# Graph stage of a fused four-layer graph network: the judgement's load ahead of the last product's low parts, and that product's matmuls split around the count and the degrees

## The chip, the cores and the metric

One Trainium2 chip, all 8 of its cores. The input of 64 batch entries is shared out, 8 to a core; each core computes the whole graph of the first layer for itself, and the cores exchange nothing. The time of a run is that of its slowest core, in microseconds of device time. A core has five engines that run their own instruction streams and meet at semaphores: TensorE (PE, matmuls), VectorE (DVE), ScalarE (ACT), GpSimd (POOL) and SyncE (SP, which issues the transfers here). The rows also show PEld (TensorE's weight loads) and DVEq (VectorE's instruction queue, for instructions that it handles itself).

## The reference, cut to what matters

```
# layer 0: a graph over the 512 features, from cosine similarity
x_norm = xn / max(norm(xn), 1e-12)                 # xn: [512, 64, 128]
mean_sim = einsum('nbl,mbl->nm', x_norm, x_norm) / B
_, idx = top_k(mean_sim, k + 1);  mask = the k = 153 best of each row, without itself
A = where(mask, mean_sim, 0)
deg = A.sum(axis=0);  dinv = where(deg > 0, rsqrt(deg), 0)
An = dinv[:, None] * A * dinv[None, :]
xw = einsum('nbl,lo->nbo', xn, adj)
x = layernorm(x + (einsum('sd,sbl->dbl', An, xw) + bias0))
# layers 1 and 2: x = layernorm(x + (W^T x + bias)), W = adj * adj
# layer 3: two attention-like kernels from the products W_lang^T W_lang and W_grav^T W_grav,
#          values through W_V and W_O (one product M = W_V^T W_O), then layernorm
```

Nearly every matmul of two f32 matrices is made of three f16 ones: each operand is split into a high part (its f16 rounding) and a low part (the rest), and high x high, high x low and low x high are summed in PSUM.

## The kernel before, in words

P is 128, T is 4 (tiles of 128 in the 512 features), G is 4 (batch entries in a group), and a core's own 8 entries are two groups, g = 0 and 1.

The kernel has three stretches. To about 119 us the similarity of all 64 entries is accumulated on TensorE. Then VectorE looks for the 153rd largest value of each of the 512 rows (row tiles t = 0 to 3) by counting above a moving bound, ending with `pick_out`, `judge`, `keep`, `gather` and `add_kept`. From about 160 us the four layers of the core's own entries run. Every engine's order is written out by hand; there is no scheduler.

The change lies in the seam between the second and third stretch. The names there:

- `judge` (L1453, L1455) sets `found` where a row's threshold is sure, and gives `found_done`. `count_found` (L563 on TensorE) sums it over the partitions by a matmul with ones; `gather` (L1461, L1463) turns the sum into an integer, `found_int`.
- `add_kept(3)` (L1423) adds the last row tile to `a_sum`, the column sums of the graph.
- `repair` loads `found_int` into a register (L1468) and branches (L1469): if any row was not found, a full search runs (it is skipped for these inputs). Then it gives `a_done` (L1473). `degrees` (L588 on TensorE, four products of a 128x128 f32 tile with a column of ones) waits for it.
- VectorE's chain of ten small operations `dcol` (L1564 to L1579) computes the inverse roots of the degrees, with one square root on ScalarE (L1136) in the middle. `spread_degrees` (L596) spreads them over the partitions on TensorE. `normalised_graph(t)` (L1586) makes row tile t of An in f32, ScalarE rounds it (`an_hi`, L1141), and VectorE and GpSimd make the low parts (`graph_low`, L1591, L2078).
- `product(k, d, ...)` computes row tile d of a product of two weight matrices, T steps e of three matmuls of 512 columns (L477 to L479). k = 2 is M. ScalarE takes the high part (`product_hi`, L991) and VectorE the low part (`m_rest(d)`, L1541, which gives `prod_used`). `product(2, 1)` is accumulated in bank 3 and `product(2, 2)` in bank 4.
- `xw(g, b)` is the product of entry b of group g with adj; ScalarE takes the high part (L1019), VectorE the low one (`xw_rest`, L1547, `xwlo_done`).
- `spread_first((0, 1))` (L629, L630, L635) is the first multiplication with An. It waits for `prod_used` of `m_rest(1)`, for `xwlo_done` of the entries 0 and 1, and for `an_hi` tile by tile.

Of the kernel before, what the change touches and what calls it, by code (L numbers as in the profile page):

```python
# [10 lines left out]
def gnn_kernel(nc, x, x_own, adj, bias0, bias1, bias2, w_lang, w_grav, w_v, w_o_turned, gate_logit, log_sigma, out):  # L11
# [3 lines left out]
    T = N // P  # L15
# [25 lines left out]
    with ctx:  # L41
# [431 lines left out]
        def _(eng):  # L473
            def product3(dst, a_hi, a_lo, b_hi, b_lo, start, stop):


                eng.matmul(dst, a_hi, b_hi, start=start, stop=False)  # L477
                eng.matmul(dst, a_hi, b_lo, start=False, stop=False)  # L478
                return eng.matmul(dst, a_lo, b_hi, start=False, stop=stop)  # L479
# [80 lines left out]
            def count_found():  # L560

                eng.wait_ge(found_done, 1)
                eng.matmul(FOUND_BANK[:, 0:T], ones[:, :], found[:, :], start=True, stop=True).then_inc(found_counted, 1)  # L563

            def product(k, d, triangle, some=range(T)):

                a, b = ((0, 0), (1, 1), (2, 3))[k]
                n = T * k + d
                eng.wait_ge(w_hi, T * (b + 1))
                eng.wait_ge(w_lo, T * (b + 1))  # L570
                if PB <= n <= 2 * T:
                    eng.wait_ge(prod_used, n - PB + 1)
                if n == 2 * T + 3:

                    eng.wait_ge(xwlo_done, NG * G)
                dst = PROD_BANK[n % PB] if n < 2 * T else M_BANK[d]
                c, r = slice(d * P, (d + 1) * P), slice(d * P if triangle else 0, N)
                for e in some:
                    last = product3(dst[:, r], w_parts[a][0][:, e, c], w_parts[a][1][:, e, c],
                                    w_parts[b][0][:, e, r], w_parts[b][1][:, e, r], start=(e == 0), stop=(e == T - 1))  # L580
                if T - 1 in some:
                    last.then_inc(prod_done, 1)

            def degrees():

                eng.wait_ge(a_done, 1)
                for t in range(T):
                    last = eng.matmul(DEG_BANK[:, t:t + 1], a_sum[:, t * P:(t + 1) * P], ones[:, 0:1],  # L588
                                      start=True, stop=True)
                last.then_inc(dg_done, 1)  # L590

            def spread_degrees():

                eng.wait_ge(dg_link, DG_LINKS - 1)
                for t in range(T):
                    last = eng.transpose(bank[5][:, t * P:(t + 1) * P], dcol[:, 4, t:t + 1].to_broadcast([P, P]),  # L596
                                         ident[:, :])
                last.then_inc(db_done, 1)

            def xw(g, b):  # L600

                n = G * g + b
                eng.wait_ge(xhi_done, n + 1)
                eng.wait_ge(xlo_done, n + 1)

                if n >= len(XW_BANK):
                    eng.wait_ge(xwlo_done, n - len(XW_BANK) + 1)
                for t in range(T):
                    c = slice(t * P, (t + 1) * P)
                    last = product3(XW_BANK[n % len(XW_BANK)][:, c], x_hi[g][:, b, c], x_lo[g][:, b, c],  # L610
                                    adj_hi[:, :], adj_lo[:, :], start=True, stop=True)
                last.then_inc(pe_xw, 1)
# [179 lines left out]
            xw(0, 0)  # L792
            xw(0, 1)
            xw(0, 2)
            count_found()
            product(2, 1, triangle=False)
            degrees()
            product(2, 2, triangle=False, some=range(2))
            spread_degrees()
            product(2, 2, triangle=False, some=range(2, T))  # L800

            eng.wait_ge(prod_used, 2 * T + 2)
            spread_first((0, 1))
# [449 lines left out]
        def _(eng):  # L1253
# [84 lines left out]
            def ready(t):  # L1338

                eng.wait_ge(search_link, last[t])  # L1340
# [85 lines left out]
            def search_fully():  # L1426

                def after(ins):
                    eng.drain()
                    eng.memset(held[:, 2:3], 0.0)  # L1430

                with eng.Fori(0, TOP_ROUNDS):
                    for t in range(T):
                        after(eng.max(top8[:, t, :], work[:, t, :]))
                        after(eng.match_replace(out=work[:, t, :], in_to_replace=top8[:, t, :], in_values=work[:, t, :],
                                                imm_value=NEG))
                for t in range(T):
                    after(eng.max(top8[:, t, :], work[:, t, :]))
                    after(eng.memset(top8[:, t, TOP_REST:8], NEG))
                    after(eng.match_replace(out=work[:, t, :], in_to_replace=top8[:, t, :], in_values=work[:, t, :],  # L1440
                                            imm_value=NEG))
                    after(eng.scalar_tensor_tensor(out=a_sb[:, t, :], in0=work[:, t, :], scalar=NEG, in1=s_sb[:, t, :],
                                                   op0=ALU.is_equal, op1=ALU.mult))
                after(eng.tensor_tensor(a_sum[:, :], a_sb[:, 0, :], a_sb[:, 1, :], ALU.add))
                for t in range(2, T):
                    after(eng.tensor_tensor(a_sum[:, :], a_sum[:, :], a_sb[:, t, :], ALU.add))
# [18 lines left out]
            def repair():  # L1465

                ready("judge")
                rows_found = eng.value_load(found_int[0:1, 0:1], min_val=0, max_val=P * T)  # L1468
                with eng.If(rows_found < P * T):  # L1469
                    ready("sum")  # L1470
                    search_fully()
                ready("sum")
                eng.sem_inc(a_done, 1)  # L1473
# [64 lines left out]
            def m_rest(d):  # L1538

                eng.wait_ge(mhi_done, d + 1)  # L1540
                eng.scalar_tensor_tensor(out=m_lo[:, d, :], in0=M_BANK[d][:, :], scalar=M_SCALE,  # L1541
                                         in1=m_hi[:, d, :], op0=ALU.mult, op1=ALU.subtract).then_inc(prod_used, 1)

            def xw_rest(g, b):
                n = G * g + b
                eng.wait_ge(xwhi_done, n + 1)
                eng.scalar_tensor_tensor(out=xw_lo[g][:, b, :], in0=XW_BANK[n % len(XW_BANK)][:, :],  # L1547
                                         scalar=XW_SCALE / ADJ_SCALE, in1=xw_hi[g][:, b, :], op0=ALU.mult, op1=ALU.subtract).then_inc(xwlo_done, 1)

            m_rest(0)  # L1550
            repair()
            m_rest(1)
            xw_rest(0, 0)
            xw_rest(0, 1)

            k = [0]

# [26 lines left out]
            def normalised_graph(t):  # L1584

                eng.scalar_tensor_tensor(out=an_f[:, t, :], in0=a_sb[:, t, :], scalar=dcol[:, 5, t:t + 1],  # L1586
                                         in1=bank[5][:, :], op0=ALU.mult, op1=ALU.mult).then_inc(anf_done, 1)

            def graph_low(t):
                eng.wait_ge(anhi_done, t + 1)  # L1590
                eng.tensor_tensor(an_lo[:, t, :], an_f[:, t, :], an_hi[:, t, :], ALU.subtract).then_inc(an_low_dve, 1)  # L1591

            eng.wait_ge(db_done, 1)
            normalised_graph(0)
            normalised_graph(1)
            normalised_graph(2)
            normalised_graph(3)
# [533 lines left out]
```

## Time and profile before

| | |
|---|---|
| median of 3 runs | 308.86 us (308.4 to 309.04) |
| the profiled execution | 308.81 us |
| its slowest core (core 6), first to last instruction | 307.1 us |
| spans of the 8 cores | 303.5 to 307.1 us |
| TensorE matmul busy, core 6 | 268.3 us (87%), 2076 instructions |
| VectorE busy | 234.6 us (76%) |
| ScalarE busy | 175.2 us (57%) |
| GpSimd busy | 141.6 us (46%) |
| mean granted TensorE clock, core 6 | 0.967 of full speed |

The profile page holds one execution on its slowest core; the span is what the core's instructions cover, and 1.7 us of the time lie around it. Busy shares are averages over stretches with different limits. What the change is worth is read from the seam, at 157 to 177 us of the span.

### The profile page before, as it was taken

To read this page: it belongs to the slowest core of one execution; us is meant where nothing else is said; L and a number is where in the kernel's file an instruction comes from. 1 tells how busy PE (TensorE), PEld (TensorE's weight loads), DVE (VectorE), ACT (ScalarE), POOL (GpSimd) and SP (SyncE) were. 2 spreads that over 40 slices of the span, in tenths; PEclk is the share of its full clock that TensorE was granted. 3 is DMA by queue.
4 is the path that set the end of the run, shared out by engine and by line. 5 is a ranking of instruction groups with operands and counts; after the bars stand their busy time and mean duration, and the time that the engine had idled before them with its cause. 6 is when DMAs were issued, how large, how long until landed. Compare 5 with 4: busy or idle time off the path is not lost.

```text
span 307.1 us, 5717 instructions; the slowest of 8 cores (303.5 to 307.1 us)
## 1 busy us (share of the span) xinstructions
PE 268.3 (87%) x2076; PEld 176.5 (57%) x2076; DVE 234.6 (76%) x581; ACT 175.2 (57%) x372; POOL 141.6 (46%) x186
## 2 busy tenths in 40 slices
PE   0398999999999999999977999879699997899980
PEld 0266777777777789996644454335236563556430
DVE  0889999999999626999994958858826466665874
ACT  3557757766775874016972477697716434244273
POOL 2556776876687799415920742443100212101421
PEclk9999999999999999999998999997989997999995
DMA  7979544544550330052000000000000000000033
GB/s 236 313 216 333 213 139 159 226 164 143 175 221 11 139 139 2 2 205 74 0 3 1 0 2 0 0 3 0 1 0 2 0 2 0 0 2 0 2 130 145
DMA packets 7581, 26.14 MB, mean 85 GB/s; under 512 B 896, under 2 KB 1024, under 8 KB 5632
## 3 DMA queue, kind: packets, MB, share of 16 engines
q1 hardware_dynamic: 7552, 25.76, 24.1%
q8 instruction: 17, 0.28, 0.4%
q14 instruction: 12, 0.10, 0.1%
HBM read 23.66 MB, written 2.10 MB: 84 GB/s over the span
## 4 chain that ended last, share of the span: by engine, by line
PE 51%; DVE 32%; ACT 9%; issue 5%; DMA 2%; POOL 1%; DVEq 0%; POOLq 0%; ACTq 0%
PE bank L490 8%; PE bank L498 8%; PE bank L477 6%; PE bank L478 6%; PE bank L479 6%; PE bank L503 5%; PE bank L500 5%; DVE ws_hi L1362 4%; DVE ss L1259 3%; PE bank L501 2%; ACT t L1100 2%; DMA h_sb<-x_turned 2%; DVE arena L1685 2%; DVE ws_lo L1672 1%; DVE bound L1377 1%
## 5 line engine op out<-in xcount | busy, mean ns | idle before, releaser
L498 PE MATMUL bank<-arena 128*128 128x512 f16 (+3 forms) x256 | 70.4, 301 | 1.4 <-DVE arena L1289 1.4
L500 PE MATMUL bank<-arena 128*128 128x384 f16 (+1 forms) x192 | 52.6, 274 | 0.0
L503 PE MATMUL bank<-arena 128*128 128x384 f16 (+1 forms) x192 | 52.5, 274 | 0.0
L490 PE MATMUL bank<-ident,y_f 128*128 128x128 f32 x256 | 39.8, 280 | 12.5 <-POOL y_f L1934 12.5
L501 PE MATMUL bank<-arena 128*128 128x128 f16 x256 | 49.6, 220 | 0.0
L1289 DVE TENSOR_TENSOR arena<-bank,arena 128x512 f16<-128x512 f32 x64 | 42.5, 681 | 4.8 <-ACT arena L905 4.7
L1259 DVE TENSOR_REDUCE ss<-t_sb 128x8 f32<-128x1024 f32 x32 | 38.7, 1210 | 7.6 <-ACT t_sb L893 7.6
L905 ACT ACTIVATE arena<-bank 128x512 f16<-128x512 f32 x64 | 37.6, 589 | 4.7 <-PE bank L490 4.7
L490 PEld LDWEIGHTS bank<-ident,y_f 128*128 128x128 f32 x256 | 30.7, 145 | 13.2 <-issue 11.3
L477 PE MATMUL bank<-arena 128*128 128x512 f16 (+1 forms) x100 | 31.8, 334 | 4.2 <-DVE arena L1685 2.9
L501 PEld LDWEIGHTS bank<-arena 128*128 128x128 f16 x256 | 25.1, 98 | 12.7 <-issue 0.4
L478 PE MATMUL bank<-arena 128*128 128x512 f16 (+1 forms) x100 | 32.0, 335 | 0.0
L479 PE MATMUL bank<-arena 128*128 128x512 f16 (+1 forms) x100 | 31.8, 334 | 0.0
L1685 DVE SCALAR_TENSOR_TENSOR arena<-bank,arena 128x512 f16<-128x512 f32 x24 | 16.1, 686 | 17.5 <-ACT arena L1065 17.5
L498 PEld LDWEIGHTS bank<-arena 128*128 128x128 f16 x256 | 25.1, 98 | 4.5 <-ACT arena L905 1.2
L1065 ACT ACTIVATE arena<-bank 128x512 f16<-128x512 f32 x24 | 14.0, 591 | 20.0 <-PE bank L479 19.9
L1934 POOL TENSOR_TENSOR y_f<-h_sb,rs 128x512 f32<-128x512 f32 x16 | 16.2, 1039 | 14.0 <-DVE rs L1281 12.8
L503 PEld LDWEIGHTS bank<-arena 128*128 128x128 f16 x192 | 18.8, 98 | 5.0 <-issue 0.2
L500 PEld LDWEIGHTS bank<-arena 128*128 128x128 f16 x192 | 18.8, 98 | 4.7 <-issue 0.2
L899 ACT ACTIVATE rs<-ssm 128x16 f32<-128x16 f32 (+1 forms) x17 | 3.7, 215 | 26.1 <-DVE ssm L1268 26.1
L477 PEld LDWEIGHTS bank<-arena 128*128 128x128 f16 x100 | 9.9, 99 | 13.7 <-issue 5.9
L2021 POOL TENSOR_TENSOR pool_held<-ones 128x1 f32<-128x1 f32 x4 | 0.8, 193 | 33.9 <-DVE nmr L1657 33.9
(280 smaller groups left out, 683.9 us busy)
## 6 DMA issues: line engine op xcount, KB each, us to landing
o_sb<-x_turned SPq DMA_DIRECT2D x3, 1024.0 KB, 8.5
t<-x_turned SPq DMA_DIRECT2D x3, 1024.0 KB, 5.1
wg_both<-x_turned SPq DMA_DIRECT2D x3, 1024.0 KB, 4.7
wl_both<-x_turned SPq DMA_DIRECT2D x3, 1024.0 KB, 4.9
h_sb<-x_turned SPq DMA_DIRECT2D x3, 1024.0 KB, 5.2
arena<-x_own SPq DMA_DIRECT2D x2, 1024.0 KB, 6.6
h_sb<-x_turned SPq DMA_DIRECT2D x2, 512.0 KB, 6.0
o_sb<-L_gnn_W_grav SPq DMA_DIRECT2D x1, 1024.0 KB, 5.1
```

Of the source, the lines that this page charges most:

```text
L477: eng.matmul(dst, a_hi, b_hi, start=start, stop=False)
L478: eng.matmul(dst, a_hi, b_lo, start=False, stop=False)
L479: return eng.matmul(dst, a_lo, b_hi, start=False, stop=stop)
L490: last = eng.transpose(XT_BANK[n % len(XT_BANK)][:, c], xn_f[:, b, c], ident[:, :])
L498: last = eng.matmul(S_BANK[t][:, r], hi[:, c], hi[:, r], start=first, stop=False)
L500: eng.matmul(S_BANK[t][:, off], hi[:, c], lo[:, off], start=False, stop=False)
L501: last = eng.matmul(CROSS_BANK[t][:, c], hi[:, c], lo[:, c], start=first, stop=end)
L503: last = eng.matmul(S_BANK[t][:, off], lo[:, c], hi[:, off], start=False, stop=False)
L905: eng.activation(xn_part(q, HI, b), XT_BANK[n % len(XT_BANK)][:, :], ACT.Copy).then_inc(xnhi_done, 1)
L1259: eng.tensor_reduce(ss[:, half.start * T:half.stop * T], sqr[:, half, :].rearrange("p b (t m) -> p (b t) m", t=T), AX.X, ALU.add).then_inc ...
L1289: eng.tensor_tensor(xn_part(q, LO, b), XT_BANK[n % len(XT_BANK)][:, :], xn_part(q, HI, b), ALU.subtract).then_inc(xnlo_done, 1)
L1685: eng.scalar_tensor_tensor(out=dst, in0=WIDE(kind, g, j)[:, :], scalar=scale, in1=hi, op0=ALU.mult, op1=ALU.subtract).then_inc(wide_used, 1)
```

## The change

On TensorE the twelve matmuls of `product(2, 1)` stood behind `count_found`; now nine stand ahead of it and three behind. `product(2, 2)` stood six matmuls behind `degrees` and six behind `spread_degrees`; now it is three ahead of `degrees`, six behind it and three behind `spread_degrees`. On VectorE `m_rest(0)` goes from before `repair` to behind it, the two `xw_rest` from before the degree chain to behind it, and `m_rest(1)` from before the degree chain to between `normalised_graph(0)` and `normalised_graph(1)`. Nothing is added or left out.

```
@@ tensor engine
             xw(0, 0)
             xw(0, 1)
             xw(0, 2)
+            product(2, 1, triangle=False, some=range(3))
             count_found()
-            product(2, 1, triangle=False)
+            product(2, 1, triangle=False, some=range(3, T))
+            product(2, 2, triangle=False, some=range(1))
             degrees()
-            product(2, 2, triangle=False, some=range(2))
+            product(2, 2, triangle=False, some=range(1, 3))
             spread_degrees()
-            product(2, 2, triangle=False, some=range(2, T))
+            product(2, 2, triangle=False, some=range(3, T))
@@ vector engine
-            m_rest(0)
-            repair()
-            m_rest(1)
-            xw_rest(0, 0)
-            xw_rest(0, 1)
+            repair()
+            m_rest(0)
...
+            xw_rest(0, 0)
+            xw_rest(0, 1)
             eng.wait_ge(db_done, 1)
             normalised_graph(0)
+            m_rest(1)
             normalised_graph(1)
```

On TensorE, around the count (L563) and up to the degrees (L588), the difference reads as follows; bank3 is `product(2, 1)`, bank4 is `product(2, 2)`, bank2 is the last `xw`.

```order
 L479 MATMUL bank2<-adj_hi,arena 128x128
-L563 MATMUL bank5<-found,ones 128x4 [waits found_done]
 L477 MATMUL bank3<-wo_both,wv_both 128x512 [waits w_lo,w_hi]
 L478 MATMUL bank3<-wo_both,wv_both 128x512
```

```order
-L477 MATMUL bank3<-wo_both,wv_both 128x512
+L563 MATMUL bank5<-found,ones 128x4 [waits found_done]
+L477 MATMUL bank3<-wo_both,wv_both 128x512 [waits w_lo,w_hi]
 L478 MATMUL bank3<-wo_both,wv_both 128x512
 L479 MATMUL bank3<-wo_both,wv_both 128x512
+L477 MATMUL bank4<-wo_both,wv_both 128x512 [waits w_lo,w_hi]
+L478 MATMUL bank4<-wo_both,wv_both 128x512
+L479 MATMUL bank4<-wo_both,wv_both 128x512
 L588 MATMUL bank1<-ones,ws_lo 128x1 [waits a_done]
```

The count now comes nine matmuls of 512 columns later in TensorE's order, and three matmuls of bank4 stand between `product(2, 1)` and the degrees.

On VectorE, from the last sum of the graph (`ws_lo`) to the second tile of An, the order before is this; L1541 from bank7 is `m_rest(0)`, from bank3 `m_rest(1)`, L1547 is `xw_rest`. The skipped search stands between the branch and the next row.

```order
L1423 TENSOR_TENSOR ws_lo<-ws_lo,o_sb 128x512 [waits search_link]
L1541 SCALAR_TENSOR_TENSOR arena<-bank7,arena 128x512 [waits mhi_done]
L1468 TENSOR_LOAD found_int [waits search_link]
...
L1541 SCALAR_TENSOR_TENSOR arena<-bank3,arena 128x512 [waits search_link,mhi_done]
L1547 SCALAR_TENSOR_TENSOR arena<-bank0,arena 128x512 [waits xwhi_done]
L1547 SCALAR_TENSOR_TENSOR arena<-bank6,arena 128x512 [waits xwhi_done]
L1564 TENSOR_SCALAR dcol<-bank1 128x4 [waits dg_done]
...
L1586 SCALAR_TENSOR_TENSOR arena<-o_sb,dcol,bank5 128x512 [waits db_done,dg_link]
L1586 SCALAR_TENSOR_TENSOR arena<-o_sb,dcol,bank5 128x512 x3
```

And so it stands in the changed kernel, whose lines on VectorE are numbered up to two higher:

```order
L1425 TENSOR_TENSOR ws_lo<-ws_lo,o_sb 128x512 [waits search_link]
L1470 TENSOR_LOAD found_int [waits search_link]
...
L1543 SCALAR_TENSOR_TENSOR arena<-bank7,arena 128x512 [waits search_link,mhi_done]
L1563 TENSOR_SCALAR dcol<-bank1 128x4 [waits dg_done]
...
L1549 SCALAR_TENSOR_TENSOR arena<-bank0,arena 128x512 [waits xwhi_done,dg_link]
L1549 SCALAR_TENSOR_TENSOR arena<-bank6,arena 128x512 [waits xwhi_done]
L1585 SCALAR_TENSOR_TENSOR arena<-o_sb,dcol,bank5 128x512 [waits db_done]
L1543 SCALAR_TENSOR_TENSOR arena<-bank3,arena 128x512 [waits mhi_done]
L1585 SCALAR_TENSOR_TENSOR arena<-o_sb,dcol,bank5 128x512 x3
```

Between the branch and the degree chain one operation of 512 columns is left of four; two stand behind the chain, and `m_rest(1)` stands between the first and the second tile of An.

## Rows read from the trace of the kernel before

**Rows 1.** The cores: span and mean granted clock.

```profile
core 5: 303.5 us, clock 0.986
core 6: 307.1 us, clock 0.967
core 7: 306.9 us, clock 0.973
```

**Rows 2.** Chain that ended last, core 6: start us, us, what.

```profile
163.81 0.42 PE bank L479
...
164.88 0.69 DVE arena L1541
165.57 1.19 DVE arena L1547 x2
...
168.07 0.66 PE bank L596 x4
```

**Rows 3.** PE in time, core 6: start us, us, engine line, operation, [idle before, releaser].

```profile
159.53 0.39 PE L563 MATMUL bank<-found,ones 128*128 128x4 f32 x2 [1.89 <-DVE found L1455]
159.78 0.38 PE L477 MATMUL bank<-wo_both,wv_both 128*128 128x512 f16 x1
160.00 0.38 PE L478 MATMUL bank<-wo_both,wv_both 128*128 128x512 f16 x1
...
164.03 0.97 PE L588 MATMUL bank<-ones,ws_lo 128*128 128x1 f32 x8
164.86 0.38 PE L477 MATMUL bank<-wo_both,wv_both 128*128 128x512 f16 x1
...
168.56 0.38 PE L477 MATMUL bank<-wo_both,wv_both 128*128 128x512 f16 x1
...
170.40 0.38 PE L629 MATMUL bank<-arena 128*128 128x512 f16 x1 [0.38 <-ACT arena L1141]
```

**Rows 4.** Clock and busy time by core, 160 to 165 us: cores 6 and 7, PEclk third from last.

```profile
160.00:165.00 5.00, 5.00 (x21) 2.58 (x20) 1.70 (x6) 0.60 (x1) 0.00 (x0) 0.66 0.01 2
160.00:165.00 5.00, 3.90 (x24) 2.45 (x25) 3.15 (x11) 1.65 (x3) 0.00 (x0) 1.00 0.01 2
```

**Rows 5.** The load and release in `repair` (L1468, L1473), core 6.

```profile
L1468 DVEq TENSOR_LOAD <-found_int x1: 542/542/542, 160.4 to 160.4; - x1
L1473 DVEq EVENT_SEMAPHORE  x1: 21/21/21, 161.6 to 161.6; - x1
```

**Rows 6.** DVE in time, core 6.

```profile
159.32 0.16 DVE L1455 SCALAR_TENSOR_TENSOR found<-pick,found 128x4 f32<-128x4 f32 x1
...
160.33 0.69 DVE L1423 TENSOR_TENSOR ws_lo<-ws_lo,o_sb 128x512 f32<-128x512 f32 x1
...
166.69 0.15 DVE L1564 TENSOR_SCALAR dcol<-bank 128x4 f32<-128x4 f32 x1
...
168.84 2.72 DVE L1586 SCALAR_TENSOR_TENSOR arena<-o_sb,dcol,bank 128x512 f32<-128x512 f32 x4 [0.75 <-PE bank L596]
```

**Rows 7.** DVE in time, core 7.

```profile
160.88 0.16 DVE L1455 SCALAR_TENSOR_TENSOR found<-pick,found 128x4 f32<-128x4 f32 x1
...
162.50 0.68 DVE L1541 SCALAR_TENSOR_TENSOR arena<-bank,arena 128x512 f16<-128x512 f32 x1
164.76 0.69 DVE L1541 SCALAR_TENSOR_TENSOR arena<-bank,arena 128x512 f16<-128x512 f32 x1 [1.58 <-ACT arena L991]
...
168.72 1.41 DVE L1586 SCALAR_TENSOR_TENSOR arena<-o_sb,dcol,bank 128x512 f32<-128x512 f32 x2 [0.75 <-PE bank L596]
```

**Rows 8.** ACT in time, core 6.

```profile
164.25 0.60 ACT L991 ACTIVATE arena<-bank 128x512 f16<-128x512 f32 x1 [4.76 <-PE bank L479]
166.87 0.21 ACT L1136 ACTIVATE dcol<-dcol 128x4 f32<-128x4 f32 x1 [2.02 <-DVE dcol L1564]
167.09 1.28 ACT L1138 ACT_TABLE_LOAD   x1
169.62 2.61 ACT L1141 ACTIVATE arena<-arena 128x512 f16<-128x512 f32 x4 [1.25 <-DVE arena L1586]
```

## The prediction

> **What bounds the kernel now.** I read four views: the cores, the chain that ended last, the timelines of TensorE, VectorE and ScalarE through the seam, and the granted clock by core.
>
> The cores come first, since the time is the slowest one's. Core 6 has 307.1 us and core 7 has 306.9, core 5 only 303.5 [rows 1]. The profiled execution took 308.81 us, so 1.7 us lie outside core 6's span; the median of the runs is 308.86, the same to 0.05. The sum below is made against 308.81.
>
> The chain of waits through the seam [rows 2] goes from `product(2, 1)` on TensorE, through ScalarE's high part (164.25 [rows 8]), to VectorE's `m_rest(1)` at 164.88, two `xw_rest` (1.19 us), and only then to the ten `dcol` operations. So the degrees' chain waits for work that it doesn't need. The degrees stood ready long before: their matmuls began at 164.03 and took 0.83 us, to 164.86 [rows 3], but the first `dcol` ran at 166.69 [rows 6].
>
> Further up there is a second delay. VectorE gave `a_done` at 161.6 [rows 5], but TensorE began the degrees at 164.03 [rows 3]. It was still in `product(2, 1)`, which could start only behind the count, and TensorE had sat idle 1.89 us waiting for the count's input [rows 3]. On core 6 that product also ran partly at the lower of the clock's two levels: its first matmuls are 0.22 us apart (159.78, 160.00 [rows 3]), a late one takes 0.42 [rows 2], and the clock granted over 160 to 165 us is 0.66 on core 6 and 1.00 on core 7 [rows 4]. Six of the eight cores show 0.66 to 0.70 there, cores 5 and 7 show 1.00. The twelve matmuls and the count took 4.5 us on core 6 (159.53 to 164.03) and would take 0.25 + 12 x 0.216 = 2.84 at full clock: the low clock costs 1.65 us. On core 6, then, the seam is bound by TensorE's order and clock down to 164.9, and by VectorE's order from there to 168.84, the first tile of An.
>
> **The change, in order of time on core 6.**
>
> The nine matmuls ahead of the count. TensorE is free from 159.53 - 1.89 = 157.64. Nine at 0.216 are 1.94, to 159.6; the count began at 159.53. It may come 0.05 late; behind it wait `gather`, the load and `a_done`. I take 0 and keep 0.1 as the other end.
>
> The load ahead of `m_rest(0)`. The load ran in VectorE's queue from 160.4 for 542 ns [rows 5], so already beside the last sum at 160.33 [rows 6]; the operation queued ahead of it held up nothing that shows. I cost this edit at 0, at best a gain of 0.1. `a_done` stays at 161.6.
>
> TensorE up to the degrees. Count 0.25 (159.53 to 159.78), then six matmuls, 1.30, to 161.1. It waits 0.5 us for `a_done`, which is now what ends last. The degrees run 161.65 to 162.5, and before they did so 164.03 to 164.86: 2.4 us earlier.
>
> VectorE. `m_rest(0)` (0.6) fits between `a_done` and the degrees' end: 161.7 to 162.3. The chain starts at about 162.6, with 0.1 for the release. Its square root on ScalarE (0.21) has nothing ahead of it: `product(2, 1)` ends at 160.4 and its high part (0.60 [rows 8]) at 161.1. From the chain's start to the spreading was 168.07 - 166.69 = 1.38 [rows 2, 6], so `spread_degrees` starts at 164.0; TensorE's six matmuls behind the degrees (1.30) end at 163.8 and are no hindrance. From the spreading to the first tile of An was 168.84 - 168.07 = 0.77: An could start at 164.75. But the two `xw_rest` now stand between, from 163.95 for 1.19, to about 165.2. The first tile starts at 165.2, and 0.4 us of the gain is lost to them. ScalarE's table load (1.28, directly behind the square root [rows 8]) ends near 164.2 and stays hidden.
>
> So the first tile comes at 165.2 for 168.84: 3.65 us earlier on core 6. For a core at full clock I count from the end of the search: core 7 has 168.72 - 160.88 = 7.84 us from `judge` to the first tile [rows 7], core 6 has 9.52 [rows 6], and the sum above gives 165.2 - 159.32 = 5.9 for both. Core 7 gains 1.95.
>
> `m_rest(1)` between the first two tiles. The first multiplication with An started 170.40 - 168.84 = 1.56 behind the first tile [rows 3, 6]. It now also waits for `m_rest(1)`, which ends one tile (2.72 / 4, or 0.66 from start to start) and 0.6 later, at 1.3 to 1.4: still inside 1.56, covered by ScalarE's rounding. If that cover were gone it would be a wait of its own. The second tile is 0.6 later against the first, at 1.27, and can be multiplied at 1.27 + 1.56 = 2.83; TensorE is ready at 1.56 + 4 x 0.216 = 2.42. That is a wait of 0.4. The third and fourth tiles come faster than TensorE uses them up. Behind them `graph_low`, `xw_rest(0, 2)` and `m_rest(2)` are later by the same 0.6 against the first tile; I see no wait of TensorE that they reach, since the low parts of An are used only behind `xw(0, 3)`.
>
> Sum: core 6 3.65 - 0.4 = 3.25 us, core 7 1.95 - 0.4 = 1.55 us. From 170 us on the same dense stretch follows, so I let all of it reach the end.
>
> From cores to the time: this execution would have had 307.1 - 3.25 = 303.85 on core 6 and 306.9 - 1.55 = 305.35 on core 7, and core 7 would set the time, 307.05. That is the gain if the slowest core is one that lost no clock here. If the slowest is one of the other kind, the gain is 3.25, and the time 305.55. Six of eight cores are of that kind, but taking their loss away makes the others the slowest more often. I take the middle, 2.5 us: **306.3 us**.
>
> **A rule against the change.** On core 7 the operation behind the branch ran at 164.76, and the one ahead of it began at 162.50 [rows 7], with 1.58 us of idle time put down to ScalarE. So up to 1.6 us behind `a_done` the trace of before cannot tell whether the branch itself holds VectorE up, because a wait for ScalarE covers that time. In the changed kernel nothing covers it: `m_rest(0)` and the degree chain stand directly behind. The Trainium skill ("Runtime: NRT & Kernel Launch", Instruction fetch mechanics) says that a taken branch out of the fetched stretch makes the engine wait for a fetch before it goes on. By that rule the sum would lose up to 1.25 us (below); by the row on `a_done`, given 0.6 us behind the load's end at 160.98 with the branch taken in between [rows 5], it loses none.
>
> **Rivals.**
>
> A. The clock falls all the same, at the count or elsewhere up to 170 us. For it: TensorE still idles 0.5 us before the degrees and 1.6 us before the first multiplication with An. Against: the 1.89 us idle ahead of the fall is filled. Each core that loses 1.65 us gains 3.25 - 1.65 = 1.6 if it also did before: about 307.2. Chance 0.13.
>
> B. The branch holds VectorE up, covered till now. At worst `m_rest(0)` starts 1.6 us behind `a_done`, at 163.2 instead of 161.7, and ends at 163.85; the chain starts 1.25 later than in my sum. Core 7 gains 0.3, core 6 2.0: about 308.5, no measurable change. Against it stand the 0.6 us of [rows 5], which include the branch. Chance 0.05.
>
> C. The gain is taken back later: another engine that didn't shift (GpSimd's low parts, ScalarE) sets a time in the layers. I see none that doesn't hang on An. Time 308.5 to 308.9. Chance 0.04.
>
> D. Slower. TensorE is idle from 165.2 to 166.75 and then enters a dense stretch. Should the clock fall there and stay low longer than in the seam before, each 512-column matmul costs 0.21 more. A core like core 7, which lost none before, comes out 0.2% slower once it loses 1.55 + 0.6 = 2.15 us, that is with more than ten matmuls at the low level (eight were it on core 6). At twice core 6's loss, 3.3 us, it would be at 306.9 + 1.75, or 310.4 in time. For it: such idle times come before falls. Against: the longest idle stretch, 1.89 us, is gone, and none of the new ones (0.5 and 1.55) is as long. Chance 0.05.
>
> **How the numbers follow.** My forecast has 0.73, the rivals 0.27. A difference of 0.2%, 0.6 us, is about what a measurement of this kernel tells from no change. The low end is the full gain on the slowest core with 0.6 us more, for a load that is ready a little sooner and clock falls that come out better later: 305.0. The high end takes in A and half of B: 307.9. Faster: forecast, A and half of B, 0.88. Same: the rest of B, C, and a little of A, 0.07. Slower: D, 0.05.
>
> **What the next profile would show.** Count within 0.1 us of 0.2 behind `judge`. TensorE idle about 0.5 us before the degrees, released by `a_done`. First `dcol` 3.3 us behind `judge`; first tile of An 5.9 us behind it, right behind the two `xw_rest` and not behind the spreading. TensorE starting An 1.56 behind that tile, with a wait near 0.4 before the second tile. Clock 1.00 over 160 to 165 us on most cores. I am wrong if the operation behind the branch starts more than 0.2 us behind `a_done`, if the low clock moves into the stretch from 166 us, or if the first layer's sums don't shift with the tile of An.

## The result and the profile after

| | before | changed |
|---|---|---|
| median of 10 runs each, taken by turns on one chip | 309.37 us | 307.23 us |
| the profiled execution, its slowest core | 307.1 us | 305.5 us |
| spans of the 8 cores | 303.5 to 307.1 us | 300.3 to 305.5 us |

The ratio is 0.9929, with a 95% interval of 0.9907 to 0.9951: 2.2 us faster (0.7%), and the interval leaves out a ratio of 1. Some executions keep pairs of cores at a lower clock for some 85 us from about 217 us on and take 312.7 us or more, whatever the kernel, and the comparisons leave them out.

The cores of the changed kernel first, to hold against [rows 1]:

```profile
core 0: 305.3 us, clock 0.974
core 1: 300.3 us, clock 0.985
core 2: 305.5 us, clock 0.974
```

Its slowest core is core 2. TensorE in time there (start us, us, engine, line, operation, idle before and releaser), which answers to [rows 3]:

```profile
161.31 0.39 PE L563 MATMUL bank<-found,ones 128*128 128x4 f32 x2
161.56 0.38 PE L477 MATMUL bank<-wo_both,wv_both 128*128 128x512 f16 x1
...
163.42 1.05 PE L588 MATMUL bank<-ones,ws_lo 128*128 128x1 f32 x8 [0.41 <-DVEq L1475]
164.34 0.38 PE L477 MATMUL bank<-wo_both,wv_both 128*128 128x512 f16 x1
...
165.92 0.65 PE L596 MATMUL bank<-ident,dcol 128*128 128x128 f32 x4
...
168.72 0.38 PE L629 MATMUL bank<-arena 128*128 128x512 f16 x1 [1.50 <-ACT arena L1143]
...
169.36 0.38 PE L630 MATMUL bank<-arena 128*128 128x512 f16 x1
169.89 0.39 PE L629 MATMUL bank<-arena 128*128 128x512 f16 x1
...
173.16 1.89 PE L635 MATMUL bank<-arena 128*128 128x512 f16 x8
```

The idle stretch before the count is gone. The degrees wait 0.41 us for `a_done`, and TensorE idles 1.50 us before the first multiplication with An. From 169.36 to 169.89 are 0.53 us where 0.22 is the step: the second tile of An is 0.31 late.

VectorE on the same core, which answers to [rows 6, 7]. L1457 is the judge's second operation, L1543 from 163.46 `m_rest(0)`, L1549 the two `xw_rest`, L1585 the tiles of An:

```profile
161.10 0.16 DVE L1457 SCALAR_TENSOR_TENSOR found<-pick,found 128x4 f32<-128x4 f32 x1
...
163.46 0.69 DVE L1543 SCALAR_TENSOR_TENSOR arena<-bank,arena 128x512 f16<-128x512 f32 x1 [0.66 <-ACT arena L993]
164.51 0.16 DVE L1563 TENSOR_SCALAR dcol<-bank 128x4 f32<-128x4 f32 x1 [0.36 <-PE bank L588]
...
165.97 1.29 DVE L1549 SCALAR_TENSOR_TENSOR arena<-bank,arena 128x512 f16<-128x512 f32 x2
167.18 0.74 DVE L1585 SCALAR_TENSOR_TENSOR arena<-o_sb,dcol,bank 128x512 f32<-128x512 f32 x1
167.83 0.68 DVE L1543 SCALAR_TENSOR_TENSOR arena<-bank,arena 128x512 f16<-128x512 f32 x1
168.43 2.06 DVE L1585 SCALAR_TENSOR_TENSOR arena<-o_sb,dcol,bank 128x512 f32<-128x512 f32 x3
```

The first tile starts when the second `xw_rest` is done, not when the spreading is. The row of `m_rest(0)` names ScalarE as its releaser, though ScalarE's last L993 ended at 163.00, 0.46 us before: what it waited for was its place behind the branch. `a_done` itself:

```profile
L1475 DVEq EVENT_SEMAPHORE  x1: 21/21/21, 163.3 to 163.3; - x1
```

Cores differ in when the search ends (159.2 to 161.1 us), so from here on times are counted from the start of the judge's second operation (L1455 before, L1457 in the changed kernel). Starts in us behind it, the same to 0.03 us on all eight cores of the changed kernel (the prediction gives no time for the low parts; 12.0 is what its two gains leave of 15.2 and 13.5):

| | before, clock falls (core 6) | before, no fall (core 7) | changed | predicted |
|---|---|---|---|---|
| count (L563) | 0.2 | 0.2 | 0.2 | 0.2 |
| `a_done` | 2.25 | 2.25 | 2.25 | 2.3 |
| degrees (L588) | 4.7 | 3.05 | 2.32 | 2.33 |
| first `dcol` | 7.4 | 5.7 | 3.41 | 3.3 |
| spreading (L596) | 8.75 | 7.1 | 4.8 | 4.7 |
| first tile of An | 9.5 | 7.84 | 6.08 | 5.9 |
| low parts (L635) | 15.2 | 13.5 | 12.06 | 12.0 |

I take the low parts as the end of the seam, since everything in it is behind them. The changed kernel reaches them 1.45 us sooner than a core of before that lost no clock, and 3.14 sooner than core 6, whose clock fell.

The clock over 160 to 165 us is 1.00 on all eight cores where [rows 4] has 0.66 on core 6; core 2 (PEclk third from last):

```profile
160.00:165.00 5.00, 4.59 (x27) 2.34 (x25) 3.57 (x14) 2.13 (x6) 0.00 (x0) 1.00 0.01 2
```

### The profile page after: what moved, and what is told of

Read it like the earlier page. It is cut to its first block, busy times and chain, and to the rows that moved or that the text cites. A ratio compares the mean times of both kernels' runs of the same rounds, so it can differ in the third digit from the quotient of the medians.

```text
span 305.5 us, 5719 instructions; the slowest of 8 cores (300.3 to 305.5 us)
## 1 busy us (share of the span) xinstructions
PE 267.2 (87%) x2076; PEld 176.0 (58%) x2076; DVE 234.7 (77%) x581; ACT 175.3 (57%) x372; POOL 141.8 (46%) x186
## 4 chain that ended last, share of the span: by engine, by line
PE 49%; DVE 32%; ACT 8%; issue 5%; DMA 2%; POOL 1%; DVEq 0%; POOLq 0%
PE bank L490 8%; PE bank L498 8%; PE bank L477 6%; PE bank L479 6%; PE bank L478 6%; PE bank L503 5%; PE bank L500 5%; DVE ws_hi L1364 4%; DVE ss L1261 3%; DMA h_sb<-x_turned 2%; PE bank L501 2%; ACT t L1102 2%; DVE arena L1687 2%; DVE ws_lo L1674 1%; ACT below L1102 1%
```

## The experiments

The theory at this point: the gain is TensorE's order, by the matmuls ahead of the count and the clock that no longer falls, and VectorE's order is worth less than it looks. The rival: both are needed, since VectorE's chain of degrees stood behind three other operations.

### TensorE's order alone

```
# the kernel before, with only the tensor engine's part of the change
             xw(0, 2)
+            product(2, 1, triangle=False, some=range(3))
             count_found()
...
# vector engine as before: m_rest(0), repair, m_rest(1), xw_rest x2, chain, tiles
```

> TensorE's new order with VectorE's old one. Times are counted from the judge operation. If TensorE's order alone brings the gain: degrees at 2.3 us as in the changed kernel; m_rest(1) and the two xw_rest (1.8 us) then run behind a_done, so the first dcol comes at about 4.15 (3.41 in the changed kernel), but nothing stands behind the chain, so the first tile of An comes at 6.3 (6.07) and no operation stands between tiles; the low parts of the first multiplication start at 11.95 (12.06). Time equal to the changed kernel's, ratio to the kernel before 0.993, no core with a low clock at 160 to 165 us. Rival, that both orders are needed: low parts at 12.8 or later, ratio 0.996 to 0.998.

VectorE on its slowest core, core 5:

```profile
161.27 0.16 DVE L1457 SCALAR_TENSOR_TENSOR found<-pick,found 128x4 f32<-128x4 f32 x1
...
162.89 1.43 DVE L1543 SCALAR_TENSOR_TENSOR arena<-bank,arena 128x512 f16<-128x512 f32 x2
164.24 1.28 DVE L1549 SCALAR_TENSOR_TENSOR arena<-bank,arena 128x512 f16<-128x512 f32 x2
165.43 0.15 DVE L1566 TENSOR_SCALAR dcol<-bank 128x4 f32<-128x4 f32 x1
167.59 2.72 DVE L1588 SCALAR_TENSOR_TENSOR arena<-o_sb,dcol,bank 128x512 f32<-128x512 f32 x4 [0.75 <-PE bank L596]
```

And TensorE:

```profile
169.14 0.38 PE L629 MATMUL bank<-arena 128*128 128x512 f16 x1 [1.02 <-ACT arena L1143]
173.26 1.03 PE L635 MATMUL bank<-arena 128*128 128x512 f16 x4
```

The first `dcol` comes 4.16 us behind the judge, 0.75 later than in the changed kernel. But the first tile is only 0.25 later (6.32), for nothing stands behind the chain, and the low parts come at 11.99 to 12.00 on the eight cores, 0.06 **sooner**. The clock falls from 158 to 168 us on none of them. Only two of its times can be compared, 306.58 and 307.34 us, too few for the ratio of 0.993 that was expected. The seam of the changed kernel is reached without VectorE's part of the change.

### VectorE's order alone

```
# the changed kernel, with the tensor engine's order of before
             xw(0, 2)
             count_found()
             product(2, 1, triangle=False)
             degrees()
             product(2, 2, triangle=False, some=range(2))
             spread_degrees()
```

> VectorE's new order with TensorE's old one. If VectorE's order is the smaller part: degrees as late as before (3.05 us behind the judge on a core without the clock's fall, 4.7 with it), first dcol 1.1 behind them, first tile of An at 6.8 or 8.5, low parts at 12.8 or 14.4 (before 13.5 or 15.2): 0.7 us gained, ratio 0.998, and the clock falls at 160 to 165 us on most cores as before. Rival, that VectorE's order brings most: ratio 0.994 to 0.995.

TensorE on core 0, whose clock did not fall (its judge is at 160.26):

```profile
160.48 0.39 PE L563 MATMUL bank<-found,ones 128*128 128x4 f32 x2 [1.91 <-DVE found L1455]
163.31 0.95 PE L588 MATMUL bank<-ones,ws_lo 128*128 128x1 f32 x8
172.94 1.24 PE L635 MATMUL bank<-arena 128*128 128x512 f16 x5
```

VectorE on core 0, the first operation of the degrees' chain:

```profile
164.30 0.16 DVE L1561 TENSOR_SCALAR dcol<-bank 128x4 f32<-128x4 f32 x1 [0.97 <-PE bank L588]
```

TensorE on core 2, where the clock fell (judge at 160.44):

```profile
160.65 0.39 PE L563 MATMUL bank<-found,ones 128*128 128x4 f32 x2 [1.90 <-DVE found L1455]
165.17 0.95 PE L588 MATMUL bank<-ones,ws_lo 128*128 128x1 f32 x8
174.80 1.46 PE L635 MATMUL bank<-arena 128*128 128x512 f16 x6
```

Low parts at 12.68 and 14.36 us, 0.83 sooner than before on either kind of core. Here VectorE's order does pay. With TensorE's old order, ScalarE's high part of `product(2, 1)` is ready only when the degrees are nearly summed, so before the change `m_rest(1)` and the two `xw_rest` ran behind the degrees and held up the chain: its first `dcol` came at 5.7, here it comes at 4.03. Of these 1.65 us, half is given back to the same operations where they stand now, behind the chain and between the tiles. The ratio to the kernel before is 0.9998 with an interval of 0.9943 to 1.0054: the timing cannot tell 0.83 us. One expectation failed: the clock fell on two of eight cores, not on most.

The two parts thus don't add, on a core whose clock does not fall: 1.5 us for TensorE's, 0.8 for VectorE's, 1.45 for both. With TensorE's order in place, VectorE's is worth -0.06.

### The load ahead of `m_rest(0)`

```
-            repair()
             m_rest(0)
+            repair()
```

> The changed kernel with m_rest(0) ahead of the judgement's load again. If the load in the queue is not held up by it: a_done 2.25 us behind the judge operation as in both kernels, first dcol at 3.4, low parts at 12.06. Rival, that the load in front matters: a_done later by up to 0.6 us, low parts at 12.3 to 12.7.

On its core 5, with the judge at 160.74:

```profile
162.36 0.68 DVE L1543 SCALAR_TENSOR_TENSOR arena<-bank,arena 128x512 f16<-128x512 f32 x1
164.15 0.16 DVE L1563 TENSOR_SCALAR dcol<-bank 128x4 f32<-128x4 f32 x1 [1.11 <-PE bank L588]
```

```profile
L1475 DVEq EVENT_SEMAPHORE  x1: 21/21/21, 163.0 to 163.0; - x1
```

`a_done` 2.25 us behind the judge, first `dcol` at 3.41, low parts at 12.06: every time equal to the changed kernel's. `m_rest(0)` ran from 162.36 to 163.04, beside the load (161.9 to 162.4) and the branch (162.8). This piece of the change moves nothing. In the kernel before, too, `m_rest(0)` stood ahead of the load, so that three operations of 512 columns stood between the branch and the chain, not four.

### The place of the count

```
-            product(2, 1, triangle=False, some=range(3))
+            product(2, 1, triangle=False)
             count_found()
-            product(2, 1, triangle=False, some=range(3, T))
```

> The changed kernel with all twelve matmuls of product(2, 1) ahead of the count. If the count's place is on the path: TensorE is free at 157.64 minus 159.32 = -1.7 us against the judge and twelve matmuls take 2.6, so the count comes at 0.9 us (0.22), a_done at 2.9 (2.25), low parts at 12.7 (12.06). Rival, that a_done is set by VectorE's last sum and not by the count: a_done at 2.25 still. Clock at full speed on all cores at 160 to 165 us in both.

VectorE on its slowest core, core 3 (judge at 160.27):

```profile
161.33 0.16 DVE L1462 TENSOR_REDUCE found_sum<-bank 128x1 f32<-128x4 f32 x1 [0.24 <-PE bank L563]
161.53 0.15 DVE L1464 CAST found_int<-found_sum 128x1 int32<-128x1 f32 x1
161.60 0.69 DVE L1424 TENSOR_TENSOR ws_lo<-ws_lo,o_sb 128x512 f32<-128x512 f32 x1
```

The count came at 0.74 us (0.2), the sum of it waited 0.24, `a_done` came at 2.58 and the low parts at 12.39: 0.33 later. The count is on the path, but `keep`, the operation that VectorE runs meanwhile, covers some 0.2 us of its lateness, and it was 0.5 late, not the 0.7 that I reckoned. The other rival is refuted with it: `a_done` does not wait for VectorE's last sum alone. `product` is cut in steps of three matmuls, and of these cuts nine ahead is the largest without a delay; ten or eleven were not run. On one core of eight the clock fell, at 164.9 us, and the expectation that it would fall on none was missed there; its low parts came at 12.64.

### Less idle time ahead of the count, and the kernel before again

```
-            product(2, 1, triangle=False, some=range(3))
+            product(2, 1, triangle=False, some=range(1))
             count_found()
-            product(2, 1, triangle=False, some=range(3, T))
+            product(2, 1, triangle=False, some=range(1, T))
```

> The changed kernel with three matmuls of product(2, 1) ahead of the count in place of nine. TensorE idles 1.24 us before the count in place of 1.89. If the idle stretch is what brings the clock down: between the two kernels, a fall at 160 to 165 us on none to half of the cores; degrees at 2.6 us behind the judge where it does not fall (count 0.22, 0.25, then twelve matmuls of 0.216 = 3.05 in all), so low parts at 12.8. If any idle ahead of the count is enough: a fall on six of eight cores, degrees at 4.7. If the idle is not the cause but chance of the run: as in the kernel before, 6 of 8.

Core 0 of it (judge at 160.68):

```profile
160.89 0.38 PE L563 MATMUL bank<-found,ones 128*128 128x4 f32 x2 [1.25 <-DVE found L1457]
163.72 0.95 PE L588 MATMUL bank<-ones,ws_lo 128*128 128x1 f32 x8
```

TensorE idled 1.25 us and the clock fell on no core; degrees at 3.05, low parts at 12.68 on all eight (2.6 in the expectation was not the sum of its own terms, which give 3.05; 12.8 was forecast for the low parts).

Since VectorE's order alone had shown two falls where the profiled run before had six, the kernel before was profiled again:

> The kernel before once more, for the clock alone: on how many cores does it fall between 158 and 164 us? With the old order on TensorE 6 of 8 cores lost clock there in the profiled run of before, 2 of 8 in the run with TensorE's old and VectorE's new order; with nine or three matmuls ahead of the count none of 40 cores did. If the rate hangs on TensorE's order: 2 to 6 of 8 here, and the degrees at 4.3 to 4.7 us behind the judge on these, 3.05 on the others. Rival, that it was a property of one execution: none of 8.

Four of its eight cores lost clock there. Core 6, and core 7, which did not:

```profile
160.00:165.00 5.00, 4.19 (x14) 1.95 (x15) 2.67 (x9) 0.76 (x2) 0.00 (x0) 0.71 0.01 2
160.00:165.00 5.00, 4.81 (x27) 2.51 (x27) 3.39 (x8) 0.60 (x1) 0.00 (x0) 1.00 0.00 2
```

In all: with the 1.9 us of idle time before the count, 12 of 24 cores in three profiled executions (6, 4 and 2 of 8); with three or nine matmuls in that time, 0 of 64 cores in eight; with twelve, 1 of 8, and later. So the fall hangs on that idle stretch, and it comes on about half of the cores, not on three in four as the one profile said. The length of the stretch alone does not decide it: in the same two executions of the kernel before TensorE idled nearly as long ahead of the spreading (1.76 us on 13 of the 16 cores, 1.36 to 1.59 on three), and the clock fell behind that stretch on none. Core 7 of the first:

```profile
167.95 0.65 PE L596 MATMUL bank<-ident,dcol 128*128 128x128 f32 x4 [1.76 <-DVE dcol L1577]
```

### The gap on VectorE filled

The changed kernel leaves VectorE idle for 0.36 us before the first `dcol`, and puts 1.8 us of other work between it and the second tile of An. This order uses the idle times:

```
+            m_rest(0)
             repair()
-            m_rest(0)
+            xw_rest(0, 0)
+            xw_rest(0, 1)
             (degree chain)
-            xw_rest(0, 0)
-            xw_rest(0, 1)
+            m_rest(1)
             normalised_graph(0)
-            m_rest(1)
             normalised_graph(1)
```

> The changed kernel with VectorE's order changed again: m_rest(0), repair, the two xw_rest, the degree chain, m_rest(1), then the four tiles without a break. If the two xw_rest behind the chain and m_rest(1) between the tiles cost what the changed kernel's profile shows (0.5 and 0.3 us): xw_rest fill the gap that VectorE has before the degrees end, first dcol at 3.5, m_rest(1) beside the spreading, first tile of An at 5.7 (6.07), low parts at 11.35 (12.06); 0.7 us faster than the changed kernel, ratio to the kernel before 0.990 to 0.991. Rival, that the time saved is lost later: low parts at 11.35 but the same span behind the judge as the changed kernel for cores with the same clock falls.

Its slowest core is core 1. VectorE, the judge at 160.65:

```profile
163.01 1.29 DVE L1549 SCALAR_TENSOR_TENSOR arena<-bank,arena 128x512 f16<-128x512 f32 x2
164.22 0.15 DVE L1565 TENSOR_SCALAR dcol<-bank 128x4 f32<-128x4 f32 x1
...
165.66 0.69 DVE L1543 SCALAR_TENSOR_TENSOR arena<-bank,arena 128x512 f16<-128x512 f32 x1
166.30 2.06 DVE L1587 SCALAR_TENSOR_TENSOR arena<-o_sb,dcol,bank 128x512 f32<-128x512 f32 x3
```

TensorE:

```profile
167.85 0.38 PE L629 MATMUL bank<-arena 128*128 128x512 f16 x1 [0.95 <-ACT arena L1143]
171.97 1.89 PE L635 MATMUL bank<-arena 128*128 128x512 f16 x8
```

The chain starts 0.16 later, the first tile 0.43 sooner, and the low parts come at 11.32 us, 0.74 sooner than in the changed kernel. The ratio to the kernel before is 0.9894, interval 0.9844 to 0.9943. It is the fastest of the versions in the seam; against the changed kernel's 0.9929 the intervals overlap.

### The three orders timed again

> The changed kernel on the same chip as the two below. Both theories: ratio to the kernel before 0.990 to 0.995, low parts 12.06 us behind the judge, no fall of the clock from 158 to 166 us.

> TensorE's new order with VectorE's old one, timed again. If TensorE's order is the whole gain (its low parts came at 12.00 us against 12.06): ratio within 0.2% of the changed kernel's. Rival, that VectorE's order brings something that the seam doesn't show: 0.3% or more behind the changed kernel.

> The filled gap timed again. Its low parts came at 11.32 us against 12.06. If that reaches the end: 0.7 us or 0.24% faster than the changed kernel in these rounds, ratio to before 0.988 to 0.992. Rival, that it is lost later: equal to the changed kernel.

Only a few times of this round can be compared: 305.07 and 306.92 us for the changed kernel, 305.53 for TensorE's order alone, 307.16 for the filled gap, 309.66 to 310.37 for the kernel before. The three expected ratios stay untested by them: the one on record for the changed kernel, 0.9661 (0.9517 to 0.9805), would set the kernel before at 316.7 us, not at 310. In the seam each repeated its first profile on all eight cores: low parts at 12.06, 12.00 and 11.33. A steadier measure than the slowest core is the mean span of all cores whose mean clock is above 0.96, over all runs (with its standard error):

| | cores | mean span |
|---|---|---|
| kernel before | 182 | 305.47 +- 0.12 us |
| VectorE's order alone | 74 | 304.06 +- 0.22 us |
| changed kernel | 122 | 303.01 +- 0.15 us |
| TensorE's order alone | 92 | 302.74 +- 0.14 us |
| filled gap | 98 | 301.90 +- 0.14 us |

The changed kernel is 2.46 us below the kernel before. The seam gives 1.45 on each core and 1.7 more on half of them, 2.3. TensorE's order alone is 0.3 below the changed kernel, within the errors of the two; the filled gap is 1.1 below it, of which the seam explains 0.74, and VectorE's order alone is 1.4 below the kernel before, where the seam gives 0.83. These standard errors are too small, for the runs were taken at different times: the changed kernel by itself has 303.36 us in its first ten runs and 302.43 in the last round. Within the last round the filled gap is 0.4 below the changed kernel and TensorE's order alone 0.5 above it, each with a standard error of 0.3.

What blurs these means is, in part at least, where the clock falls later on, which differs from core to core. So compare cores with the same later falls, near 207, 221 and 255 us, by the time from the judge to the last instruction (the span less the judge's start):

| | cores | judge to end |
|---|---|---|
| kernel before, clock also falls in the seam | 2 | 147.6 to 147.7 us |
| kernel before, no fall in the seam | 2 | 146.0 to 146.2 us |
| VectorE's order alone, no fall in the seam | 2 | 145.0 to 145.1 us |
| changed kernel | 5 | 144.4 to 144.6 us |
| TensorE's order alone | 3 | 144.3 to 144.4 us |
| filled gap | 6 | 143.7 to 144.1 us |

Two of these cores are the slowest ones shown above: that of TensorE's order alone (judge at 161.27) and that of the filled gap (judge at 160.65). Their spans:

```profile
core 5: 305.6 us, clock 0.973
core 1: 304.3 us, clock 0.973
```

On such cores the gains of the seam reach the end as they are: 1.5 to 1.7 us for the changed kernel (1.45 in the seam), and over 3 where the clock had fallen too (3.14). The filled gap has 0.7 to 0.8 more on five of its six cores (0.74), so nothing of it is lost later. TensorE's order alone is the changed kernel's equal or 0.1 better.

## Why the prediction held, and which of its steps missed

**The time.** 306.3 us was forecast, in 305.0 to 307.9, and 307.23 was measured. The forecast gain was 2.5 us on 308.81, a ratio of 0.992; 0.9929 was measured, 2.1 to 2.2 us. Of the 0.9 us by which the time was missed, some 0.35 are in the gain, less than its interval tells, and the rest lies in the base: the first three runs of before were 308.4 to 309.04 us, all ten had a median of 309.37.

**The count and the load.** Held: the count at 0.2 us, `a_done` unmoved at 2.25, and the load's place worth nothing, which its own experiment shows.

**The degrees.** They came at 2.32 us as summed. Their matmuls took 0.92 to the next one (163.42 to 164.34), not 0.83. They now start behind an idle stretch; in every profile in which they do it is 0.91 or 0.92, and 0.81 with no idle time ahead at full clock. The first `dcol` came 0.17 behind them, where 0.1 was put in for the release, so at 3.41 for 3.3. These are the mis-sized terms, 0.1 us and more together.

**The first tile.** At 6.08 for 5.9, by that 0.1 and by the chain, which took 1.46 us to the first `xw_rest` (164.51 to 165.97) for 1.35 in the sum. The two `xw_rest` did cost about what was said, 0.5 us for 0.4: without them the tile could have come 0.77 behind the spreading, at 5.6. With them ahead of the chain and `m_rest(1)` right behind it, the tile comes at 5.65.

**The wait before the second tile.** 0.31 us measured, 0.4 forecast.

**The seam in all.** Gains of 1.45 and 3.14 us for the two kinds of cores, 1.55 and 3.25 forecast. The misses are small and of both signs, and no term of the sum hid a large one.

**From cores to the time.** The middle between the two kinds was a guess, and that it came out near is in part luck. The one profile couldn't tell that about half of the cores, not six of eight, lose clock there; that this is why the middle fits is argued, not shown. The time is set by something that the prediction left out. The slowest cores of the changed kernel (0, 2 and 5 in its profile) lose clock three times later on, near 207, 221 and 255 us, and their search ended late (160.8 to 161.1). Core 3 loses it as often, but its search ended at 159.8, and it has 304.4 us. Core 1, at 300.3, lost clock there once. The row of the third on core 2, and the same stretch on core 1:

```profile
250.00:259.00 9.00, 7.25 (x31) 3.49 (x30) 6.90 (x16) 4.09 (x8) 2.31 (x2) 0.81 0.00 0
250.00:259.00 9.00, 8.59 (x45) 4.50 (x45) 6.95 (x15) 3.37 (x6) 0.89 (x1) 1.00 0.00 0
```

**The reading that was wrong.** The prediction said that the seam is bound by VectorE's order from 164.9 us on, as the chain of waits shows [rows 2]. That is so before the change, and the step from it to the gain was left out: what that order is worth once TensorE's is mended. Then ScalarE's high part of `product(2, 1)` is early, `m_rest(1)` and the two `xw_rest` run straight behind `a_done`, while the degrees are being summed, and keeping them there costs nothing: the chain starts 0.75 later, no operation stands behind it or between the tiles, and the low parts come at 12.00 against 12.06. All of the seam's gain is reached by TensorE's order and the clock that no longer falls.

**The rivals.** A (the clock falls all the same) did not happen on any of 56 cores in seven profiles of the changed kernel and its variants with nine matmuls ahead; with twelve ahead it did on one of eight. B (the branch holds VectorE up) is refuted: `m_rest(0)` started 0.11 us behind `a_done`, with nothing to cover a wait. The rule of the Trainium skill ("Runtime: NRT & Kernel Launch", Instruction fetch mechanics) applies to a target outside the fetched stretch; this branch shows no sign of a wait, so its target seems to lie inside, which no run here tested. C (taken back later) is refuted: on cores with the same later falls the time from the judge to the end shrank by all of the seam's gain. D (a fall ahead of An) did not happen in the changed kernel, though TensorE idled 1.50 us there.

## What to carry to other kernels

When a chain of waits passes first through one engine's order and then through another's, mend the first and read the chain anew before touching the second: the second may have been waiting only because of the first. Fill an engine's idle time ahead of a wait with work that comes behind it, as much as fits and no more (nine matmuls here; twelve cost 0.33 us), and put the rest of another engine's work into its own idle times rather than behind the chain. Count a clock's falls over all cores of several executions before a gain is put down to them. And where such falls make the times differ, compare cores that had the same ones.

## What was not expected of the hardware

The seam repeats to 0.03 us on all cores and in all executions, apart from the clock and one `a_done` that came 0.08 late. The spread of the changed kernel's spans, 300.3 to 305.5 us, is the end of the search (159.2 to 161.1) and the later falls of the clock. Where they come counts as much as their number: from the judge to the end the core with none took 141.3 us, the one with a single fall near 206 took 141.0, the two with a single fall near 218 took 142.4 and 142.9, and the four with three 144.4 to 144.6.

Behind the 1.9 us of idle time ahead of the count the clock went from 2.4 to 1.2 GHz on 12 of 24 cores, behind 1.25 us in the same place on 0 of 8. Behind 1.76 us ahead of the spreading it fell on none of 13, and behind 1.50 ahead of An on none of 39 (the changed kernel twice, `m_rest(0)` ahead of the load, and the two other places of the count). The fall comes 0 to 1.6 us behind the end of the idle stretch, at a different time on each core. What picks the cores on which it falls stays open, as does the one fall at 164.9 us with all twelve matmuls ahead; there TensorE had idled 0.95 us before the degrees.
